# Expert weights and biases fetched during routing, ahead of the last stage

## The diff under test

The buffers of the weights and biases move out of `experts` and live through both stages; the biases now hold all eight experts. `route` loads the first bias as 64 rows of 128, the second one broadcast to 125 partitions, and w1 and w2 of experts 0 and 1, from SyncE's queue at pairs 6, 9, 11, 13 and 15. TensorE turns the first bias behind its last count, and ScalarE copies it into place. `experts` issues no bias loads, and weights from expert 2 on; the wait for weights of TensorE counts accordingly.

```diff
@@ -1774,7 +1774,9 @@
         xT_done, xT_ready, gate_done, own = s("route_xT_done"), s("route_xT_ready"), s("gate_done"), s("route_dve")
         made, masked, logits_read = s("route_consts"), s("route_mask"), s("logits_read")
         hot_ready, counted, exp_done = s("hot2_ready"), s("counted"), s("gate_exp")
-        slots_ready, out_sent = s("slots_ready"), s("x2_sent")
+        slots_ready, out_sent, expert_in = s("slots_ready"), s("x2_sent"), s("expert_early")
+        b1_in, b1_turned = s("expert_b1_in"), s("expert_b1_turned")
+        b1_rows = sb(nc, scope, "b1_rows", [EXPERTS * FF // P, P])
         scattered = [s(f"rows_scattered{u}") for u in range(2)]
 
         tiles = lambda g: (2 * STARTS[g], 2 * ENDS[g])
@@ -1790,10 +1792,22 @@
                     spread_rows(sp, tin[:, p % 4], of_pair(m.mix_d, p), inn[p % 4])
                     if p >= 4:
                         x2_out(p - 4)
+                    if p == 6:
+                        sp.dma_start(b1_rows[:, :], m.io["L0_ffn_b1"].rearrange("e (q p) -> (e q) p", p=P)).then_inc(b1_in, 16)
+                        sp.dma_start(m.b2[:, :, :].rearrange("p e d -> p (e d)"),
+                                     m.io["L0_ffn_b2"].rearrange("(a e) d -> a (e d)", a=1).to_broadcast([NODES_T, EXPERTS * D])
+                                     ).then_inc(expert_in, 16)
+                    if p in (9, 13):
+                        e = (p - 9) // 4
+                        sp.dma_start(m.w1[:, e], m.w1_flat[e * D:e * D + D, :].rearrange("(r p) f -> p r f", p=P)).then_inc(expert_in, 16)
+                    if p in (11, 15):
+                        e = (p - 11) // 4
+                        sp.dma_start(m.w2[:, e], m.w2_flat[e * FF:e * FF + FF, :].rearrange("(q p) d -> p q d", p=P)).then_inc(expert_in, 16)
                 for p in range(PAIRS - 4, PAIRS):
                     sp.wait_ge(added, p + 1)
                     x2_out(p)
                 sp.wait_ge(out_sent, LANDED * PAIRS)
+                sp.wait_ge(expert_in, 16 * 5)
 
             @block.gpsimd
             def _(pool):
@@ -1992,6 +2006,10 @@
                 for g in range(len(ENDS)):
                     if g not in PICKED.values():
                         count(g)
+                pe.wait_ge(xT_ready, PAIRS)
+                pe.wait_ge(b1_in, 16)
+                pe.transpose(pT[0][:, 0:EXPERTS * FF // P], b1_rows[:, :], m.ident[0:EXPERTS * FF // P, 0:EXPERTS * FF // P]
+                             ).then_inc(b1_turned, 1)
 
             @block.scalar
             def _(act):
@@ -2010,6 +2028,8 @@
                 for g in range(len(ENDS)):
                     if g not in PICKED.values():
                         exps(g)
+                act.wait_ge(b1_turned, 1)
+                act.copy(m.b1[:, :, :].rearrange("p e q -> p (e q)"), pT[0][:, 0:EXPERTS * FF // P])
 
 
 def experts(nc, m, out):
@@ -2027,10 +2047,7 @@
         y = sb(nc, scope, "ye", [NODES_T, 2, HT, D])
         mask = sb(nc, scope, "maske", [NODES_T, D], U32)
         clipped = sb(nc, scope, "clipped", [NODES_T, D])
-        w1 = sb(nc, scope, "w1", [P, 2, 2, FF])
-        w2 = sb(nc, scope, "w2", [P, 2, FQ, D])
-        b1 = sb(nc, scope, "b1", [P, 2, FQ])
-        b2 = sb(nc, scope, "b2", [NODES_T, 2, D])
+        w1, w2, b1, b2 = m.w1, m.w2, m.b1, m.b2
         pT = [ps(nc, scope, f"eT{k}") for k in range(2)]
         pF = [ps(nc, scope, f"eF{k}") for k in range(4)]
         pY = [ps(nc, scope, f"eY{k}") for k in range(2)]
@@ -2048,13 +2065,10 @@
             def _(sp):
                 for n in range(TURNS):
                     e, v = n // 2, n // 2 % 2
-                    if n % 2 == 0:
-                        if e >= 2:
-                            sp.wait_ge(y_ready, (2 * e - 2) * HT)
+                    if n % 2 == 0 and e >= 2:
+                        sp.wait_ge(y_ready, (2 * e - 2) * HT)
                         sp.dma_start(w1[:, v], m.w1_flat[e * D:e * D + D, :].rearrange("(r p) f -> p r f", p=P)).then_inc(w_in[v], 16)
                         sp.dma_start(w2[:, v], m.w2_flat[e * FF:e * FF + FF, :].rearrange("(q p) d -> p q d", p=P)).then_inc(w_in[v], 16)
-                        sp.dma_start(b1[:, v], m.io["L0_ffn_b1"][e:e + 1, :].rearrange("a (q p) -> p (a q)", p=P)).then_inc(w_in[v], 16)
-                        sp.dma_start(b2[:, v, :], m.io["L0_ffn_b2"][e:e + 1, :].to_broadcast([NODES_T, D])).then_inc(w_in[v], 16)
                     if n >= 4:
                         sp.wait_ge(rows_ready, (n - 3) * HT)
                         sp.wait_ge(named, n - 3)
@@ -2073,7 +2087,8 @@
                 turn_rows(0)
                 for n in range(TURNS):
                     e, v = n // 2, n // 2 % 2
-                    pe.wait_ge(w_in[v], 64 * (e // 2) + 64)
+                    if e >= 2:
+                        pe.wait_ge(w_in[v], 32 * (e // 2))
                     pe.wait_ge(xT_ready, n * 2 + 2)
                     for q in range(FQ):
                         if q >= 4:
@@ -2104,10 +2119,9 @@
 
                 take_turned(0)
                 for n in range(TURNS):
-                    v = n // 2 % 2
                     for q in range(1, FQ, 2):
                         act.wait_ge(fc1_done, n * FQ + (q + 1))
-                        act.activation(hT[:, q, :], pF[q % 4][:, 0:W], ACT.Relu, bias=b1[:, v, q:q + 1]).then_inc(h_act, 1)
+                        act.activation(hT[:, q, :], pF[q % 4][:, 0:W], ACT.Relu, bias=b1[:, n // 2, q:q + 1]).then_inc(h_act, 1)
                     if n + 1 < TURNS:
                         take_turned(n + 1)
                     for k in range(HT):
@@ -2132,14 +2146,14 @@
 
                 def take_hidden(n, q):
                     dve.wait_ge(fc1_done, n * FQ + (q + 1))
-                    dve.tensor_scalar(hT[:, q, :], pF[q % 4][:, 0:W], b1[:, n // 2 % 2, q:q + 1], 0.0, ALU.add, ALU.max
+                    dve.tensor_scalar(hT[:, q, :], pF[q % 4][:, 0:W], b1[:, n // 2, q:q + 1], 0.0, ALU.add, ALU.max
                                       ).then_inc(h_ready, 1)
 
                 def take_rows(n, k):
                     if n >= 2:
                         dve.wait_ge(sent[n % 2], 16 * HT * (n // 2))
                     dve.wait_ge(fc2_done, n * HT + (k + 1))
-                    dve.tensor_tensor(y[:, n % 2, k, :], pY[k % 2][0:NODES_T, 0:D], b2[:, n // 2 % 2, :], ALU.add).then_inc(y_ready, 1)
+                    dve.tensor_tensor(y[:, n % 2, k, :], pY[k % 2][0:NODES_T, 0:D], b2[:, n // 2, :], ALU.add).then_inc(y_ready, 1)
 
                 def finish(n, k):
                     if n < 0:
@@ -2260,6 +2274,9 @@
                 phase(convolve, "conv1", H1, D1, m.tab1, m.er1, m.acc, True, False)
             phase(finish_first)
             phase(convolve, "conv2", 1, D, m.tab2, m.er2, m.acc, False, True)
+        tl = lambda name, shape: sb(nc, ctx, name, shape)
+        m.w1, m.w2 = tl("w1", [P, 2, 2, FF]), tl("w2", [P, 2, FF // P, D])
+        m.b1, m.b2 = tl("b1", [P, EXPERTS, FF // P]), tl("b2", [NODES_T, EXPERTS, D])
         phase(route, out)
         phase(experts, out)
 
```

## What the kernel has to compute

```python
# h: 6250 rows of 256, normalised; E = 8 experts, F = 1024
logits = x @ gate_w + gate_b
probs = softmax(logits); idx = argmax(probs); prb = probs[idx]
pos = running count of the expert's tokens - 1      # in token order
kept = pos < C                                      # C = ceil(1.25 * T / E)
buf[idx, pos] = x                                   # dropped where not kept
hmid = relu(buf @ w1[e] + b1[e])
ybuf = hmid @ w2[e] + b2[e]
y = ybuf[idx, pos] * (prb * kept)
out = x + nan_to_num(y)
```

## Where the time went without the edit

| stretch (us) | what runs | PE busy us | DVE busy us | POOL busy us | granted clock | share of DMA engines busy |
|---|---|---|---|---|---|---|
| 2490 to 2512 | routing, before the scatters | 17.72 | 19.45 | 5.19 | 0.50 | 0.50 |
| 2550 to 2570 | routing with scatters | 12.48 | 17.70 | 17.06 | 0.50 | 0.59 |
| 2590 to 2610 | the last scatters, the barrier | 0.00 | 0.00 | 10.48 | 0.50 | 0.24 |
| 2610 to 2620 | the last stage before its first work | 0.00 | 0.00 | 0.00 | 0.50 | 1.07 |
| 2620 to 2630 | its first matmuls | 7.32 | 2.77 | 0.19 | 0.52 | 1.04 |
| 2700 to 2800 | experts | 100.00 | 53.56 | 18.19 | 1.00 | 0.19 |

### Its profile

How to read it: one execution, slowest core, us unless ns; L and a number is a source line. 1 busy time by engine, 2 the same in 40 slices (tenths; PEclk the granted TensorE clock), 3 DMA queues, 4 the chain that set the end, 5 groups by cost and what they waited for, 6 DMA issues and landing times. The chain is left out here.

```text
span 3092.5 us, 59642 instructions
## 1 busy us (share of the span) xinstructions
PE 2561.9 (83%) x14583; PEld 1892.5 (61%) x14583; DVE 2113.0 (68%) x6072; ACT 1489.5 (48%) x4116; POOL 1829.9 (59%) x1929
## 2 busy tenths in 40 slices
PE   5878888888888887858878788887888863999998
PEld 4745655555555654746766676666767653666665
DVE  5457777777777777847777777777777883455555
ACT  2366776767777764654444454444444310221221
POOL 3277777777777773247777776776767455111111
PEclk8967778888877888978989898898989955999999
DMA  6766665656665663965555554555545265222320
GB/s 191 232 182 170 172 169 159 174 164 171 170 167 167 168 166 89 294 205 145 153 155 158 149 154 139 149 158 141 152 139 159 81 170 149 65 56 82 76 60 7
DMA packets 287216, 456.56 MB, mean 148 GB/s; under 512 B 75633, under 2 KB 201903, under 8 KB 286993
## 3 DMA queue, kind: packets, MB, share of 16 engines
q0 software_dynamic: 94800, 238.85, 28.8%
q1 hardware_dynamic: 175084, 199.83, 22.0%
q10 hardware_dynamic: 17108, 15.64, 1.7%
HBM read 374.20 MB, written 82.56 MB: 148 GB/s over the span
## 5 line engine op out<-in xcount | busy, mean ns | idle before, releaser
L1157 POOL DMA_INDIRECT conv_rows<-tab,idx_all x1664 | 1597.1, 960 | 567.2 <-issue 485.2
L1405 DVE TENSOR_TENSOR acc<-acc,ps_conv_pA 125x265 f32 (+1 forms) x1664 | 698.1, 420 | 370.2 <-PE ps_conv_pA L1508 246.9
L1508 PE MATMUL ps_conv_pA<-conv_wr,conv_hot 128*125 128x265 f32 x1664 | 612.9, 492 | 6.4 <-DVE acc L1405 3.4
L1508 PE MATMUL ps_conv_pA<-conv_rows,conv_hot 128*125 128x257 f32 x1664 | 547.9, 435 | 6.2 <-DVE acc L1405 4.4
L1508 PEld LDWEIGHTS ps_conv_pA<-conv_wr,conv_hot 128*125 128x125 f32 x1664 | 354.9, 233 | 118.0 <-issue 33.2
L1508 PEld LDWEIGHTS ps_conv_pA<-conv_rows,conv_hot 128*125 128x125 f32 x1664 | 320.7, 209 | 71.4 <-DVE acc L1405 15.5
L1191 ACT ACTIVATE conv_hot<-iota,dl_all 128x125 f32<-128x125 f32 x832 | 261.6, 385 | 105.5 <-PE ps_conv_pA L1508 101.2
L2187 POOL DMA_INDIRECT out_dram<-ye,who x64 | 79.3, 1240 | 385.3 <-DVE ye L2158 339.5
L1346 DVE TENSOR_TENSOR conv_wr<-conv_rows,ps_conv_pX 128x1056 f32<-128x1056 f32 x208 | 258.7, 1244 | 0.7 <-ACT ps_conv_pX L1200 0.7
L1342 DVE TENSOR_SCALAR conv_hot<-iota,dl_all,conv_ex 128x125 f32<-128x125 f32 x832 | 234.8, 352 | 2.2 <-ACT conv_ex L1200 0.7
L2094 PE MATMUL ps_eY<-w,hTe 128*125 128x256 f32 x1024 | 224.8, 380 | 0.8 <-issue 0.8
(11 more groups left out here) (292 smaller groups left out, 3723.9 us busy)
## 6 DMA issues: line engine op xcount, KB each, us to landing
conv_dl_b<-step_dl SPq DMA_DIRECT2D x104, 512.0 KB
conv_rows<-tab,idx_all POOLq DMA_INDIRECT x1664
w<-in_L_ffn_w_dram SPq DMA_DIRECT2D x16, 1024.0 KB
z_d<-skip_out SPq DMA_DIRECT2D x50, 224.0 KB
z<-z_d SPq DMA_DIRECT2D x25, 448.0 KB
xbuf<-zeros SPq DMA_DIRECT2D x50, 162.5 KB
conv_flags<-step_flag SPq DMA_DIRECT2D x468, 8.1 KB
xr<-xbuf SPq DMA_DIRECT2D x16, 455.0 KB
```

The costliest lines, as they stand in the source:

```text
L1157: pool.indirect_dma_start(out=rows[:, slot, k, :], out_offset=None, in_=table[:, :], in_offset=bass.IndirectOffsetOnAxis(ap=m.idx_all[:, n ...
L1405: dve.tensor_tensor(part, part, pA[(u * GROUP + k) % len(pA)][0:NODES_T, 0:W].rearrange("p (a c) -> p a c", a=1), ALU.add).then_inc(add_do ...
L1508: pe.matmul(pA[(u * GROUP + k) % len(pA)][0:NODES_T, 0:W], hot[:, k, :], rows[:, u % RING, k, 0:C] if folded else wr[:, q % 2, k % CHUNK, ...
```

## On the chip

Run time stayed within half a per cent, down by 0.2%.

The kernel takes 3083.84 us after the change (median of 12 runs, 3081.37 to 3088.42), 3091.11 before it on the same chip (12 runs, 3084.05 to 3095.52). The ratio is 0.998, with a 95% interval of 0.9972 to 0.9989: about 7 us or 0.2% faster, and by the interval some 3.4 to 8.7 us. The profiled execution after took 3084.0 us, with a span of 3082.3.

What follows compares the result with a forecast made beforehand. The last stage, gapless on TensorE once started, was bound at its start by token rows waiting in the transfer queue. 3091.45 - 7.8 (rows sooner) + 0.5 (second bias in routing) = 3084.2 us, range 3082.2 to 3088.5.

Steps and rivals of the forecast that it cites:

- The rows' landing: Head of the last stage: token rows, issued at 2607.55, land 4 to 5 us later, near 2612.2, not 2619.98; gain 7.8 us.
- TensorE's slow first matmuls: Start of the last stage: TensorE still starts at its low clock, so these matmuls stay as they are.
- The 5.04 us of issues ahead of the rows: Head of the last stage: four issues, weights and biases of expert 0, fill 2607.55 to 2612.59 before the first token rows.
- The charge of 0.5 us in routing: Routing stage: 0.5 us of cost added for the broadcast second bias, the transfer held most likely to overrun.
- The delay of 3 to 6 us for each pair's rows: Routing: each 1 MB every two pairs delays rows perhaps 3 to 6 us, inside the lead of 8, so just absorbed.
- the transfer named as the likeliest to overrun: Routing: the broadcast second bias, charged 0.5 us.
- the forecast's way to slower: Routing: five large transfers hold rows beyond the lead, each stalling VectorE over 2 us; stage end shifts 11, about 3095; slower 0.06.
- Turning the first bias: End of routing: it falls before GpSimd's last scatters and is free.

## Review

### Why the prediction was right

The forecast was 3084.2 us, with 7.3 us of gain; 3083.84 was measured, with 7.27 between the medians. The way was right; that the sum came so close is in part luck. The runs fix the gain only to some 3.4 to 8.7 us, and two terms were off in opposite directions: the head of the last stage gave less than was put down for it, and routing cost nothing. The main cause is the one forecast: at the head of the last stage the token rows no longer wait behind expert 0's weights and biases. VectorE got them 5.69 us after the stage's first issue, in place of 12.46, the first matmul with weights started at 10.20 in place of 17.06, and those 6.86 us are nearly all of the 7.16 by which that stage became shorter.

- **The rows' landing.** It was sized at some 4.65 us after the issue, from routing's first load of half the bytes; it measured 5.69, and rows with nothing large ahead of them in three other kernels 4.29, 5.07 and 5.15. The gain of this term was 6.77 us, not 7.8. It is the term of the sum that was most off, by no more than this load scatters from profile to profile.
- **TensorE's slow first matmuls "stay as they are".** Nearly: TensorE's granted clock is 0.50, its lower level of 1.2 GHz, while it idles for the rows, and the first pass of w1 took 16.10 us before and 15.82 after, against 13.41 at full clock. Over eight kernels it ran from 15.36 to 16.64, so this is taken as scatter of about half a microsecond to either side; nothing ties it to the change.
- **The 5.04 us of issues ahead of the rows.** They were put down as a stretch of the path, ahead of the landing. Their place on the path was right, their nature was not: 3.42 of them was the second bias's issue, held up by what lay ahead of it. With the weights gone but both biases left in place the two bias issues took 0.87 us together. So the split of the gain is not one of issue against landing. With the weights alone fetched early the first matmul came 4.36 us sooner, with the biases alone 2.01: weights about two thirds, biases about one third, and of the biases only the second one, 1 KB to each of 125 partitions (1.94 us when it alone was put back; the first one alone nothing).
- **The charge of 0.5 us in routing.** Routing took 131.25 us in place of 130.63, and the 0.62 is no cost of the added 5 MB: VectorE's wait for the first pair's rows, ahead of any of them, grew from 2.64 to 3.29, and from its first add to the last stage's first issue routing took 126.79 us in place of 126.83. The charge was for nothing. The transfer engines were busy from 0.99 to 1.08 of their time for 30 us, and VectorE still had every pair's rows in time.
- **The delay of 3 to 6 us for each pair's rows, with 8 to spare.** That the lead would absorb the transfers was right, its size was not. Pair 7's rows, behind the second bias, landed 11.48 us after their issue in place of 2.84, 8.6 us more, and were there 0.97 us before VectorE used them. In two other kernels with the same load at that place 1.15 and 1.46 us were left. So the transfer named as the likeliest to overrun nearly did, and that routing cost nothing hung on a microsecond. The limit is real: with the same transfers issued in one burst VectorE waited 14.11 us for that pair and routing grew by 14.81. That was the forecast's way to slower, and the spacing by two pairs is what kept it away.
- **Turning the first bias** fell between the last count and GpSimd's last scatters and is in no chain, as said.

What the forecast did not ask is how much the order alone would bring. With nothing fetched early, and the rows merely issued ahead of the weights, the first matmul came 3.45 us sooner, half of the gain; TensorE then idled 5.95 us, most of it for expert 0's transfers, the second bias last. Its wait counts all four of them, though the first matmul reads only one, which had landed 6.7 us before the wait ended; a finer wait was not tried.

### What to carry to other kernels

At the head of a stage, list what the first instruction needs and issue that first; then see which transfer lands last, and move that into the stage before. Small transfers in an odd shape are worth as much attention as large ones: here 125 KB spread over 125 partitions held the first matmul up 1.94 us, 2 MB of weights some 4.4 to 4.9. Transfers added to a running stage are free as long as each fits into the lead that the stage's own loads have, so space them out; issued together, they block the queue that those loads need, and the stage pays one for one. That an engine shows no wait does not say how near it came to one: compare when its data landed with when it used them, here 0.97 us apart in place of 9.60.

### What the runs showed of the hardware that was not expected

- An issue on SyncE's queue can be held up by what lies ahead of it: it took 0.39 to 0.47 us for a 1 MB load at most places, 11.92 us for one that was the fourth large load in a row. Such a long issue is then no work of its own, and the next load, however urgent, waits to be issued: pair 7's rows were issued at 2509.01, after VectorE had begun to wait for them. How much has to lie ahead no run here shows.
- 1024 pieces of 4 bytes ahead of the rows did not delay them (5.07 us against 4.29 to 5.69), while 125 pieces of 1 KB did (7.54); the first load landed in 16 parts, the second in five. With 1 MB of the same shape ahead, in routing, the last ten of 29 parts of pair 7's rows landed 7.4 us behind the others.
- With the transfer engines at 1.08 of their time, VectorE's work in routing went on unslowed: 26.22 us busy in 30, against 26.25 before.
